# Two-layer transformer with routed experts on one core: expert units by chunk, gating by groups of batches, later loads

### What is the reference?

```python
h = concat([patches(x) @ W + b, table[x_txt] + positions])        # 16 x 548 x 64
h = h + attn0(layernorm(h))                                       # relu attention, feed-forward, layernorm
# L0_ffn: one expert per token, capacity 1370, in order of the tokens
logits = x @ gate_w + gate_b
idx = argmax(softmax(logits)); prb = the chosen probability
pos = (cumsum(one_hot(idx), axis=0) * one_hot(idx)).sum(-1) - 1
kept = pos < C
buf = zeros((E, C, D)).at[idx, where(kept, pos, C)].set(x, mode='drop')
hmid = relu(einsum('ecd,edf->ecf', buf, w1) + b1)
ybuf = einsum('ecf,efd->ecd', hmid, w2) + b2
h = h + nan_to_num(ybuf[idx, min(pos, C - 1)] * (prb * kept))
h = h + attn1(layernorm(h))                                       # linear attention in 16 heads, gelu projection
h = h + ffn1(layernorm(h))                                        # two of 8 gelu experts, all 8 computed
```

### Which lines change?

- Expert units run by chunk: the first 4 tiles of all 8 experts, then the next 4, then the last 3. Each unit has its own load and its own store, with 4 buffers for loads and 3 for results. Batch 0 gathers once the first 16 units are stored, batch 1 once all 24 are. The units' steps are sorted into the second stage's order.
- `expert_out` is filled with zeros.
- `gate`, `count` and `place` run once for a group of batches: four groups cover batches 0 to 10, and 11 to 15 are alone. `xt3` has 8 buffers, up from 4.
- Turns and pair products work on full 128 x 128 tiles.
- The middle and late loads wait for the first batch's turn `t1`, the zeros for `slots_buf` for the second and third, those for `expert_out` for the fourth and fifth.
- All numbers of the order tables are new.

```diff
-XT3 = 4
+XT3 = 8
+TURNED = SLOTS + 1
+GROUPS = ((0, 1, 2), (3, 4, 5), (6, 7, 8), (9, 10), (11,), (12,), (13,), (14,), (15,))
+XL, YO = 4, 3
...
+def expert_units(start, step, count, stages):
+    return [(start + (u + lag) * step, name, u) for u in range(count) for lag, name in stages]
...
-        MOE, SQUEEZE_TWO, DOWN_LAG, GELU_LAG, WEIGH_LAG, SUM_LAG = 159.75, {}, 1.25, 0.5, 2.5, 1.5
-        POOL_TWO = ((-39.5, "gather_first"), (-23.5, "gather_rest"), (5, "scale"), ...
+        MOE, SQUEEZE_TWO, DOWN_LAG, GELU_LAG, WEIGH_LAG, SUM_LAG = 171.5, {}, 1.25, 0.5, 2.5, 0
+        B_START, B_STEP, B_READY = -34.5, 2.7, -60
+        POOL_TWO = ((-17.25, "gather_first"), (-9.25, "gather_rest"), (1.5, "scale"), ...
...
-        PE_TWO = ((64.5, "t4"), (65.5, "kv"), (81.5, "gram"), ...
+        PE_TWO = ((75.25, "t4"), (77.5, "kv"), (95.5, "gram"), ...
...
-        DVE_TWO = ((35, "mixed"), (38.75, "mixed_stats"), (61.5, "norm4"), ...
+        DVE_TWO = ((43, "mixed"), (45, "mixed_stats"), (67, "norm4"), ...
...
-        B_STEPS = [(e, c) for e in range(E) for c in range(0, ET, 4)]
+        B_STEPS = [(e, c) for c in range(0, ET, 4) for e in range(E)]
...
+        FIRST_UNITS = 2 * E
...
         def pool_second(pool):
-            for k in range(2):
-                pool.wait_ge(sem(f"expert_out{k}"), 16 * E // 2)
...
             def gather_y(b, slots):
+                if b <= 1 and slots[0] == 0:
+                    stored(pool, (FIRST_UNITS, NU)[b])
...
+            for name, b in in_order(PE_TWO, MOE, SQUEEZE_TWO, units(MOE, 0, "up") + units(MOE, DOWN_LAG, "down", 2)
+                                    + expert_units(B_START, B_STEP, NU, ((0, "b_turn"), (1.1, "b_up"), (2.6, "b_down"), (4.15, "b_back")))):
...
+            for name, b in in_order(ACT_TWO, MOE, SQUEEZE_TWO, units(MOE, GELU_LAG, "gelu") + expert_units(B_START, B_STEP, NU, ((0, "b_stack"), (1.5, "b_relu")))):
...
+            for name, b in in_order(DVE_TWO, MOE, SQUEEZE_TWO, units(MOE, WEIGH_LAG, "weigh") + expert_units(B_START, B_STEP, NU, ((0, "b_low"), (3.1, "b_bias"), (4.4, "b_copy"))) + [(B_READY, "second_ready", 0)]):
...
             sp.wait_ge(sem("early_in"), EARLY_IN)
+            sp.wait_ge(sem("t1"), 1)
             sp.dma_start(fw1, i["fw1"]).then_inc(sem("middle_in"), 16)
...
+            sp.wait_ge(sem("t1"), 1)
             sp.dma_start(ew1, i["ew1"]).then_inc(sem("late_in"), 16)
...
             for e in range(E):
+                sp.wait_ge(sem("t1"), 2 + e // 4)
                 sp.dma_start(slots_buf[e * CP:(e + 1) * CP, :]...).then_inc(sem("slots_zeroed"), 16)
+            for e in range(E):
+                sp.wait_ge(sem("t1"), 4 + e // 4)
+                sp.dma_start(expert_out[e * CP:(e + 1) * CP, :]...).then_inc(sem("out_zeroed"), 16)
...
+            for u in range(NU):
+                load_unit(sp, u)
+                if u >= 2 * XL:
+                    store_unit(sp, u - 2 * XL)
+            for u in range(NU - 2 * XL, NU):
+                store_unit(sp, u)
...
             def gate(b):
...
+                g, last_one = group_of(b)
+                if not last_one:
+                    return
+                n = len(GROUPS[g]) * SLOTS
...
             def count(b):
...
+                pe.matmul(dst[:, 0:n, :], tri_b[:], o[:, 0:n, :], start=True, stop=False, skip_group_check=True)
+                for s in range(n):
+                    counted = ones_img if s % SLOTS == 0 else ones_b
+                    last = pe.matmul(dst[:, s + 1:n + 1, :], counted[:], bs(o[:, s, :], n - s), start=False, stop=(s == n - 1), skip_group_check=True)
```

More of the change, by code:

```diff
@@ L82, in in_order, with group_of @@
     return [(name, b) for _, _, name, b in sorted(plan)]
+def group_of(b):
+    for g, members in enumerate(GROUPS):
+        if b in members:
+            return g, b == members[-1]
+def expert_units(start, step, count, stages):
+    return [(start + (u + lag) * step, name, u) for u in range(count) for lag, name in stages]
 def units(middle, lag, name, step=1):
@@ L143, in early_fusion_kernel @@
         ident = w["ident"]
-        tri_b, ones_b = sb("tri_b", [P, P], BF16), sb("ones_b", [P, P], BF16)
+        tri_b, ones_b, ones_img = (sb(n, [P, P], BF16) for n in ("tri_b", "ones_b", "ones_img"))
         eps_t = sb("eps_t", [P, 2])
@@ L155, in early_fusion_kernel @@
         slot_f, slot_i = sb("slot_f", [P, NB, SLOTS]), sb("slot_i", [P, NB, SLOTS], I32)
-        top_w, kept = sb("top_w", [P, NB, SLOTS]), sb("kept", [P, NB, SLOTS])
+        top_w, ratio_w, kept = (sb(n, [P, NB, SLOTS]) for n in ("top_w", "ratio_w", "kept"))
         carry = sb("carry", [P, E])
@@ L165, in early_fusion_kernel @@
         zt = sb("zt", [P, SLOTS, D])
-        xt, xt3 = pair("xt", [P, SLOTS, D]), pair("xt3", [P, SLOTS, D], depth=XT3)
+        xt, xt3_t = pair("xt", [P, TURNED, D]), sb("xt3", [P, XT3, TURNED, D])
+        xt3 = [xt3_t[:, k] for k in range(XT3)]
         uu = pair("uu", [P, SLOTS, D])
@@ L184, in cut @@
             return early_x[:, start + k * size:start + (k + 1) * size].rearrange("p (a c) -> p a c", a=shape[0])
[L186 to L188 removed]
+        at0 = E * RIGHT
+        xl = [cut(at0, k, (4, D)) for k in range(XL)]
+        yo = [cut(at0 + XL * 4 * D, k, (4, D)) for k in range(YO)]
+        at0 += (XL + YO) * 4 * D
+        by = [early_x[:, at0 + k * LEFT:at0 + (k + 1) * LEFT] for k in range(2)]
         bx = [q[:, 0:512] for q in qst]
[L190 removed]
+        bg = [scratch[:, k * J * 512:(k + 1) * J * 512].rearrange("p (j n) -> p j n", j=J) for k in range(2)]
         def bc(a, n):
@@ L224, in early_fusion_kernel @@
[L224 to L228, removed]
@@ new lines, in early_fusion_kernel @@
+        ACT_ONE = ((49.25, "roots1"), (96.75, "stack1"), (108.25, "q_high"), (121.5, "k_high"), (137, "relu0"), (137.75, "relu1"), (148.5, "relu2"),
+                   (153.75, "relu3"), (159.75, "relu4"), (166.75, "o_copy"), (187.5, "stack2"), (194.75, "ffn_relu"), (206.5, "y_copy"),
+                   (227.75, "root2"), (249.5, "root3"), (270.75, "stack3"))
+        DVE_ONE = ((36.5, "norm1a"), (44.75, "norm1b"), (103, "q_low"), (112, "k_low"), (130.75, "vals"), (167.75, "resid"), (215.75, "norm2a"),
+                   (227, "norm2b"), (233, "norm3a"), (255, "norm3b"), (267, "gate"), (280, "place"))
@@ L272, in early_fusion_kernel @@
         x5 = spare[:, 1280:1280 + SLOTS * D].rearrange("p (s c) -> p s c", s=SLOTS)
-        total = [spare[:, 1600 + k * RIGHT:1600 + (k + 1) * RIGHT] for k in range(2)]
+        total = [spare[:, 1600 + k * ODD:1600 + (k + 1) * ODD] for k in range(2)]
         wide_x = X[:].rearrange("p b s c -> p (b s c)")
@@ L277, in early_fusion_kernel @@
         w8t = [ff[1][0:E * SLOTS, (1 + k) * P:(2 + k) * P] for k in range(2)]
-        yg, kvt, ksq = uu, kv_t[0], kv_t[1]
+        free_t = xt3_t[:].rearrange("p k s c -> p (k s c)")
+        kvt, ksq, *hl5 = [free_t[:, k * SLOTS * 2 * D:(k + 1) * SLOTS * 2 * D].rearrange("p (s c) -> p s c", s=SLOTS) for k in range(4)]
+        yg = uu
         gram_s, p1_s, kv_s, a_s, fold_b = ff[0][0:D + 1, 0:D + 1], ff[0][0:D + 1, 128:128 + D], ff[0][0:D, 256:256 + D], ff[0][0:D, 384:384 + D + 1], ff[1][:, 0:D]
@@ L510, in back, with act_second @@
                 pe.wait_ge(sem("summed"), (b + 1) * (POS - 1))
[L511 to L516, removed]
+                turn_back(pe, total[b % 2], 1).then_inc(sem("back"), 1)
+            table = dict(first_experts, t5_even=t5_even, t5_odd=t5_odd, gram=gram, gains_k=gains_k, t4=t4, gains_v=gains_v, route=route, by_q=by_q, kv=kv, by_proj=by_proj, proj=proj, t8=t8, back=back, up=up, down=down_two)
+            for name, b in in_order(PE_TWO, MOE, SQUEEZE_TWO, units(MOE, 0, "up") + units(MOE, DOWN_LAG, "down", 2)
+                                    + expert_units(B_START, B_STEP, NU, ((0, "b_turn"), (1.1, "b_up"), (2.6, "b_down"), (4.15, "b_back")))):
                 table[name](b)
-        def act_second(act):
+        def act_second(act, first_experts):
             def roots4(b):
@@ L578, in gelu_half @@
                 act.wait_ge(sem("up"), J * n + j + 1)
+                if n < UNITS and j == 0:
+                    act.wait_ge(sem("b_down"), NU)
                 if n >= UNITS:
@@ L591, in copy_w8 @@
                 act.activation(w8t[b % 2], bank(1)[0:E * SLOTS, 0:P], ACT.Identity).then_inc(sem("w8t"), 1)
-            for k in range(2):
-                act.wait_ge(sem(f"expert_out{k}"), 16 * E // 2)
-            table = dict(roots4=roots4, roots_kv=roots_kv, roots5=roots5, stack4=stack4, square=square, gelu_proj=gelu_proj, stack5_even=stack5_even, stack5_odd=stack5_odd, high5=high5, copy_w8=copy_w8, gelu=gelu)
-            for name, b in in_order(ACT_TWO, MOE, SQUEEZE_TWO, units(MOE, GELU_LAG, "gelu")):
+            table = dict(first_experts, roots4=roots4, roots_kv=roots_kv, roots5=roots5, stack4=stack4, square=square, gelu_proj=gelu_proj, stack5_even=stack5_even, stack5_odd=stack5_odd, high5=high5, copy_w8=copy_w8, gelu=gelu)
@@ L778, in route_first @@
```

(118 more changed lines are left out.)

208 lines of the change are left out of this document (97 added, 111 removed).

### What does the profiler show before the change?

One profiled execution on the slowest core, in us unless ns is written; L12 is line 12 of the kernel. 1 busy time (PEld: TensorE's weight loads), 2 busy tenths in 40 slices (PEclk: granted clock), 3 DMA queues, 4 the chain that ended last, 5 costly groups with the idle time before them and its releaser, 6 DMA issues.

```text
span 900.7 us, 16212 instructions
## 1 busy us (share of the span) xinstructions
PE 759.7 (84%) x4934; PEld 558.3 (62%) x4934; DVE 613.3 (68%) x2290; ACT 527.0 (59%) x949; POOL 439.4 (49%) x457
## 2 busy tenths in 40 slices
PE   4599899999995299814599999999999999999995
PEld 2366666666773266503377767777777767777774
DVE  1668999997778155457656777777867778766531
ACT  1365555554531266412247987779776887777753
POOL 3743557672444600075644766567565673422322
PEclk9699999998985599955569999999999999999998
DMA  7500000000000122200022202222122211222220
GB/s 247 200 16 10 11 18 21 19 13 3 3 3 3 34 73 73 80 20 12 4 53 52 55 15 52 59 59 49 20 52 59 59 25 42 52 58 59 58 58 14
DMA packets 43776, 40.79 MB, mean 45 GB/s; under 512 B 19322, under 2 KB 38282, under 8 KB 43306
## 3 DMA queue, kind: packets, MB, share of 16 engines
q1 hardware_dynamic: 34906, 33.44, 14.5%
q0 software_dynamic: 7200, 4.17, 2.1%
q10 hardware_dynamic: 1584, 2.14, 0.7%
HBM read 31.61 MB, written 10.58 MB: 47 GB/s over the span
## 4 chain that ended last, share of the span: by engine, by line
PE 29%; issue 8%; DVE 8%; POOL 6%; ACT 5%; DMA 0%; POOLq 0%; DVEq 0%; ACTq 0%
PE psum L496 8%; PE psum L973 6%; PE psum L974 4%; POOL uu L357 2%; PE psum L471 2%; PE psum L951 2%; ACT scratch L581 2%; POOL prob L397 2%; PE psum L944 2%; DVE prob L669 2%; PE psum L422 1%; POOL ex L387 1%; PE psum L938 1%; DVE scratch L676 1%; ACT L581 1%
## 5 line engine op out<-in xcount | busy, mean ns | idle before, releaser
L581 ACT ACTIVATE scratch<-psum,fb 128x584 f32<-128x584 f32 x256 | 177.6, 744 | 94.6 <-PE psum L974 92.8
L397 POOL TENSOR_TENSOR prob<-prob,scratch 128x292 f32<-128x292 f32 x112 | 84.3, 753 | 135.5 <-DVE scratch L828 131.6
L496 PE MATMUL psum<-scratch,w_fw 128*64 128x256 f32 (+1 forms) x1024 | 145.8, 415 | 0.0
L357 POOL DMA_INDIRECT uu<-expert_out,slot_i x80 | 82.8, 1035 | 86.1 <-DVE H L628 66.5
L973 PE MATMUL psum<-kh,fw_hi 128*128 128x292 f32 x352 | 107.2, 327 | 14.1 <-ACT scratch L581 13.6
L903 POOL DMA_INDIRECT slots_buf<-xt,slot_i x80 | 81.0, 1012 | 70.0 <-DVE slot_i L1542 35.7
L496 PEld LDWEIGHTS psum<-scratch,w_fw 128*64 128x64 f32 x1024 | 97.8, 142 | 21.2 <-issue 1.2
L828 DVE SCALAR_TENSOR_TENSOR scratch<-psum,w_fb,X 128x292 f32<-128x292 f32 x112 | 57.7, 515 | 62.3 <-PE psum L496 61.8
L889 POOL DMA_INDIRECT emb<-in_table,w_ids x64 | 62.1, 970 | 71.8 <-DVE stats L1315 51.7
L974 PE MATMUL psum<-kh,fw_lo 128*128 128x292 f32 x352 | 93.9, 293 | 0.0
L973 PEld LDWEIGHTS psum<-kh,fw_hi 128*128 128x128 f32 x352 | 67.7, 192 | 31.1 <-ACT scratch L581 17.3
(11 more groups left out here) (268 smaller groups left out, 1793.3 us busy)
## 6 DMA issues: line engine op xcount, KB each, us to landing
X<-share_buf SPq DMA_DIRECT2D x16, 584.0 KB, 5.9
X<-share_buf SPq DMA_DIRECT2D x16, 512.0 KB, 7.7
slots_buf<-zeros SPq DMA_DIRECT2D x8, 352.0 KB
X<-slots_buf SPq DMA_DIRECT2D x8, 352.0 KB, 3.2
expert_out<-X SPq DMA_DIRECT2D x8, 352.0 KB, 2.4
out<-H SPq DMA_DIRECT2D x16, 128.0 KB
X<-in_patches ACTq DMA_DIRECT2D x1, 1728.0 KB, 7.2
slots_buf<-xt,slot_i POOLq DMA_INDIRECT x80, 2.1
```

The costliest lines, as they stand in the source:

```text
L357: pool.indirect_dma_start(yg[b % 2][0:rows, s, :], None, expert_out, bass.IndirectOffsetOnAxis(slot_i[0:rows, b, s:s + 1], 0), bounds_chec ...
L397: pool.tensor_tensor(total[b % 2], total[b % 2], part[m % PARTS], ALU.add).then_inc(sem("summed"), 1)
L496: last = pe.matmul(bank(6 + n % 2)[h * D:(h + 1) * D, 0:z], w["fw2"][:, e * J + j, :], hid[(J * n + j) % (J * UNITS)][:, h, 0:z], start=(j ...
L581: act.activation(hid[(J * n + j) % (J * UNITS)], both(2 + 2 * j), ACT.Gelu, bias=fb1[:, e * J + j:e * J + j + 1]).then_inc(sem("gelu"), 1)
```

### How fast was the old version?

| | |
|---|---|
| median of 3 runs | 903.93 us (901.21 to 907.96) |
| the profiled execution | 902.64 us, span 900.7 us |
| busy, share of the span | TensorE 84%, VectorE 68%, ScalarE 59%, GpSimd 49% |

### What did the forecast say?

The prediction took three slow joints around the change, with TensorE nearly always busy elsewhere. From 903.9 us it took 11 (store and gathers), 8 (grouped gate and place) and 1 (deferred loads): 884 us, 8 times in 10 between 866 and 899.

### Faster or slower?

Run time went down by 4.7%.

| | before | after |
|---|---|---|
| median | 903.73 us (899.08 to 908.36, 10 runs) | 861.14 us (860.45 to 862.41, 10 runs) |
| ratio | | 0.9532, 95% interval 0.9507 to 0.9558 |
| profiled execution, span | 902.64 us, 900.7 us | 861.36 us, 859.5 us |
| TensorE busy | 759.7 us, 4934 instructions | 728.6 us, 4863 instructions |

What follows compares the result with a forecast made beforehand.

Steps and rivals of the forecast that it cites:

- a danger, 1.3 us more a batch: Second stage: new orders of all engines fit worse, 1.3 us more for each of 16 batches, 21 us, giving 905 us.
- First stage: Gate and place by three batches remove seven passes of 13 small VectorE operations: half a microsecond a batch, 8 us.
- TensorE's fullness: First stage: TensorE, 19.1 of 20 us busy, remains nearly full, so only an estimated half microsecond a batch is gained.
- cost nothing visible: Wider turns and extra zeros: claimed to cost nothing visible, with no term in the sum.
- Join of experts and second stage: Between expert and second stage: the last store and batch 0's gathers leave the path, about 11 us.
- the last eight units would not be hidden behind the second stage: Expert stage: all 24 units still stand ahead of batch 0's first turn on TensorE and its mixing on VectorE.
- Deferred loads: Start of the kernel: deferred loads and zeros free the first batches' gathers, 1 us.

### Why was the prediction wrong?

The forecast was 884 us, with a range of 866 to 899 us. Measured were 861.14 us. The direction was right, but the forecast gain of 20 us is less than half of the 42.6 us that were measured. The main cause of the difference is the new order of ScalarE's steps in the second stage, with which two table loads a batch go away: with this alone undone, the kernel took 879.33 us.

**The main cause that was missed, and the step that failed: the second stage.** The forecast's sum has no term for the second stage. It took the new order of the second stage as neutral, and named it only as a danger, 1.3 us more a batch. It was 18.5 us faster between the first `up` of the dense experts and the last result. The step failed because the order numbers were not read against each other. In ScalarE's old list, the square roots of the linear attention (`roots_kv`) and those of the layernorm behind it (`roots5`) stand a gelu unit apart, so each pays a table load of 1.28 us and one back to gelu; in the new list they are neighbours. That takes two of six loads a batch away where batches overlap, 87 to 61 in all. With only that pair parted again the new kernel took 879.33 us in place of 861.14 us, and with all the old numbers of the second stage 876.11 us. The numbers were in the diff: 75.25 and 112.25 - 32 = 80.25, with a gelu unit at 77.75, became 90 and 90.5 with none between. The merge is thus needed for the gain. That it alone, put into the old order, would give all of it was not tried. TensorE's waits between 487 and 703 us point the same way: with the old numbers 11.1 us for gelus and 6.1 us for VectorE, in the new kernel 6.7 us and 4.7 us.

The rule is in the Trainium skill, "ScalarE: Activation LUTs", section "Table sets: the hidden batching unit": activation calls are to be batched by table set, and sqrt and gelu are in different sets. The trace agrees, with 13 loads fewer in 216 us.

**Why ScalarE, 78% busy, could set the pace.** Between 487 and 703 us ScalarE was busy 168 us before and 158 us after, so its share is no bottleneck in either. What counts is the place of the loads: they stand ahead of a gelu that frees a PSUM bank, which TensorE's next step needs. With the pair parted TensorE waited 16.2 us for gelus in that stretch, with the longest wait 1.7 us, against 6.7 us and 0.5 us in the new kernel.

**The granted clock, not reckoned at all.** Before, it fell from 2.4 to 1.2 GHz seven times outside the joints (the two stretches around the expert stage in which it is at half anyway). There single waits of TensorE reach 2.4 us in the first stage; in the second, most batches have one of 1.2 us, and one wait is 1.7 us. After the change it never fell, with waits of at most 1.0 us from 60 to 243 us in the first stage, and of at most 0.7 us in the second but for one of 1.2 us near its start and one of 1.5 us at its end. With the pair parted, every full batch has a wait of 1.7 to 1.9 us, and it fell six times in the second stage, 3.4 us each; five of the falls begin 0.3 to 1.7 us behind such a wait. Not every long wait has one: with gating for each batch alone the first stage had eleven waits of 1.0 to 1.4 us and no fall.

**How the 18.2 us divide.** From one batch's last step to the next one's the new kernel takes 27.0 us. With the pair parted it is 27.6 to 28.1 us in batches without a fall of the clock and 29.4 to 29.7 us in those with one. So the waiting costs some 0.8 us in each of eleven full batches, 9 us, and the six falls some 1.7 us each, 10 us. The split is worked out from the pace, not measured apart.

**First stage: the mechanism was right, its size was not.** The forecast was 8 us, half a microsecond a batch, for gate, count and place run once for a group of batches; the stage's new order and its wide turns were taken for nothing. The first expert unit came 16.1 us earlier, and at a TensorE step near the end of the stage it was 17.9 us. Gate, count and place run for each batch alone cost 10.1 us, so the term itself was nearly right. The old order numbers of this stage cost 7.9 us, with three falls of the granted clock, 6.8 us each, that the new order does not have; at half speed these can cost up to 10 us, as much as the whole. The kernel before has 10.2 us at half in this stage, up to 5 us of its time. The parts overlap: measured at the first expert unit, groups (11.8 us), order (8.3 us) and wide turns (3.1 us) are together more than the 16.1 us that the stage gained. VectorE was 18.6 of 20 us busy and TensorE 19.1 us; the forecast let TensorE's fullness cap the gain, but TensorE went through the stage 18 us faster. What a nearly full TensorE can still gain lies in what its busy share does not show: short waits, falls of the clock, and the distance of the starts behind a narrow tile.

**Wide turns, forecast to "cost nothing visible": they cost nothing, and they gain.** The turns are TensorE's transposes, three for each batch's tokens, and the change padded the last of three, and the last pair product, to 128 x 128. With these back at 36 x 64 and the like the kernel took 867.96 us, 6.8 us more. The narrow matmul itself is shorter (219 ns against 272 ns at the same clock), but the next full one starts 0.46 us behind the first turn and not 0.24 us, and lasts 401 ns and not 382 ns. Where a matmul on a 128 x 64 tile follows, it starts 0.46 and 0.42 us behind, so there the full turns save little. The Trainium skill, "TensorEngine Tiling (Array Packing)", section "Key Properties", says that a change of the tiling mode drains TensorE; these starts agree, as the long distance stands wherever the tile size changes.

**Join of experts and second stage: right in mechanism, too large in size.** The forecast was 11 us for the last store and batch 0's gathers, which no longer wait for the last eight of the 24 expert units. Batch 0's mixing indeed moved from 11.6 us behind the last unit's turn back to 0.7 us. With the gathers waiting for all units again, the kernel took 867.59 us, so the net worth is 6.5 us. In that kernel batch 0's mixing came 9.8 us later, but batch 1's only 6.4 us, as batch 1 gathers behind the last unit in both kernels; the first dense expert was 6.4 us later too. From the last unit to the first dense expert the change gained 8.5 us; the other 2 us are not put down to a cause. That the last eight units would not be hidden behind the second stage was right: the expert stage is 69 to 70 us in both.

**Deferred loads: forecast 1 us, open.** The DMA engines' busy share from 20 to 26 us fell from 0.97 to 0.02, yet the first turn is 0.6 us later than before (27.4 us against 26.8 us). From 26 to 100 us TensorE did 384 instructions after and 398 before; with the old order numbers of the first stage and the deferred loads it did 406. So the new order starts slower, and a gain of the loads of about 1 us is not excluded; no run isolates them.

### What carries over to other kernels?

On an engine that switches between two kinds of function, write down the order of the calls modulo the period before judging a reordering: the neighbour of a call can belong to another batch. One number moved by 0.75 put a pair of table loads back into every batch here, and cost 18 us. Single waits on a nearly full TensorE can cost more than themselves: batches in which the granted clock fell behind a wait of 1.7 to 1.9 us took some 1.7 us more, though not every such wait had a fall. And look at the distance of starts, not at durations, when matmuls of different tile sizes follow each other.

### What did the runs show of the hardware that was not expected?

- A table load took 1.283 us every time, and where the function's input was there, it started within 0.02 us of the load's end (554.06 + 1.28, then 555.36). The Trainium skill, "ScalarE: Activation LUTs", section "What ACT_TABLE_LOAD costs", states 1283 ns as well, and 1380 ns of draining on top; the trace does not agree on the draining: there is no such gap in front of the load (with the pair parted the roots at 562.94 us took 0.28 us, and the load began at 563.24 us), so here the measured 1.28 us hold.
- Three turns of which the last is 36 x 64 hold up the next full matmul by 0.14 to 0.22 us more than three full ones, though the sum of their durations is smaller.
- A shift of one instruction of 0.34 us in ScalarE's order changed how often the granted clock fell in the second stage from none to six times (one profiled execution of each).
